# The second bias of a sparse expert layer as one stacked bfloat16 product in a later unit

## The edit

The bias is loaded sixteen times, into all 128 rows, and split into bfloat16 parts: rows 0 to 63 keep the first part, rows 64 to 95 the second, rows 96 to 127 the third. The combine weights, which exist as three bfloat16 parts already, are copied to three of the four blocks of 32 columns (the second block and the unused columns stay zero), turned by TensorE, and multiplied with the stacked bias in one bfloat16 pass per 128 tokens, in unit 4. The scatter of unit 0 opens the PSUM banks. One edge chunk moves from behind the output layer of unit 7 to behind that of unit 0.

```diff
-UNITS = [Unit(0, False, (0, 0), 0, (0, 0), (0,), (64,), 2, 1),
+UNITS = [Unit(0, False, (0, 0), 0, (0, 0), (0,), (64,), 2, 2),
...
-         Unit(7, False, (6, 7), 0, (0, 1), (0, 1), (32, 32), 3, 4)]
+         Unit(7, False, (6, 7), 0, (0, 1), (0, 1), (32, 32), 3, 3)]
...
-        be2_sb = sb("be2_sb", [EXPERTS, D])
+        be2_rows = sb("be2_rows", [P, D])
+        be2_parts = sb("be2_parts", [P, D], BF16)
+        cw_rows = sb("cw_rows", [P, NT, 4, 4, EXPERTS], BF16)
+        cw_rowsT = sb("cw_rowsT", [P, N], BF16)
...
-            load(be2_sb[:], L0_ffn_be2, "ld_be2")
...
             load_be1(0, range(4), 0)
+            for q in range(P // EXPERTS):
+                load(be2_rows[q * EXPERTS:(q + 1) * EXPERTS, :], L0_ffn_be2, "ld_be2")
...
+            g.memset(cw_rows[:], 0.0).then_inc(sig("const_sort"), 1)
...
@@ VectorE, unit(n) @@
                 if i == 0:
+                    dve.wait_ge(sig("F0_cw_parts"), 1)
                     for t in range(NT):
-                        take_cwT("F0", t, OUT)
+                        v.tensor_copy(cw_rows[:, t, 0, 0:CW_PARTS, :], cw_parts[:, t])
+                        v.tensor_copy(cw_rows[:, t, 2:4, 0:CW_PARTS, :], cw_parts[:, t].unsqueeze(1)
+                                      .broadcast_to([P, 2, CW_PARTS, EXPERTS])).then_inc(sig("F0_cw_rows"), 1)
...
@@ behind y_lo @@
+                if i == 1:
+                    dve.wait_ge(sig("F0_cw_rows"), NT + 1)
+                    v.tensor_copy(cw_rowsT[:], PS[:, GB, 0:N]).then_inc(sig("F0_cw_rows"), 1)
+                if i == 2:
+                    dve.wait_ge(sig("F0_be2_parts"), 1)
+                    v.tensor_tensor(be2_rows[2 * B:P, :], be2_rows[2 * B:P, :], be2_parts[2 * B:P, :],
+                                    ALU.subtract).then_inc(sig("F0_be2_parts"), 1)
+                if i == 3:
+                    dve.wait_ge(sig("F0_be2_parts"), 3)
+                    v.tensor_tensor(be2_parts[3 * B:P, :], be2_rows[3 * B:P, :], be2_parts[3 * B:P, :],
+                                    ALU.subtract).then_inc(sig("F0_be2_parts"), 1)
...
@@ ScalarE, unit(n), behind y_hi @@
+                if i == 1:
+                    act.wait_ge(sig("ld_be2"), 16 * (P // EXPERTS))
+                    a.activation(be2_parts[:], be2_rows[:], ACT.Copy).then_inc(sig("F0_be2_parts"), 1)
+                if i == 2:
+                    act.wait_ge(sig("F0_be2_parts"), 2)
+                    a.activation(be2_parts[2 * B:P, :], be2_rows[2 * B:P, :], ACT.Copy).then_inc(sig("F0_be2_parts"), 1)
...
@@ TensorE, scatter(i) @@
-                        ins = mm(PS[:, OUT + t, :], put[:, i % 2, t * P:(t + 1) * P], of[:], start=False,
+                        ins = mm(PS[:, OUT + t, :], put[:, i % 2, t * P:(t + 1) * P], of[:], start=i == 0 and part == 0,
...
@@ TensorE, unit(n) @@
                     weights_of(0)
-                    for t in range(NT):
-                        transpose_cw("F0", t, OUT)
                     edges(0, front)
...
                 elif n.heavy:
                     if i == 1:
-                        pe.wait_ge(sig("ld_be2"), 16)
-                        pe.wait_ge(*at("F0", "cwT", NT))
                         for t in range(NT):
-                            mm(PS[:, OUT + t, :], cwT[:, t * P:(t + 1) * P], be2_sb[:], start=True, stop=False)
+                            pe.wait_ge(sig("F0_cw_rows"), t + 1)
+                            ins = mm(PS[:, GB, t * P:(t + 1) * P], cw_rows[:, t].rearrange("p j i e -> p (j i e)"), ident_b[:],
+                                     start=True, stop=True)
+                        ins.then_inc(sig("F0_cw_rows"), 1)
+                    if i == 4:
+                        pe.wait_ge(sig("F0_cw_rows"), NT + 2)
+                        pe.wait_ge(sig("F0_be2_parts"), 4)
+                        for t in range(NT):
+                            mm(PS[:, OUT + t, :], cw_rowsT[:, t * P:(t + 1) * P], be2_parts[:], start=False, stop=False)
                     scatter(i - 1)
...
                 if i % 2 == 0:
+                    if i == 2:
+                        pe.wait_ge(sig("F0_cw_rows"), NT + 2)
                     gather(i + 1)
```

More of the change, by code:

```diff
@@ L94, in build @@
             "exp": {"F0": NT, "F1": NT, "F2": 1, "F3": NT}, "cw": dict.fromkeys(routed, NT),
-            "cwT_ps": dict.fromkeys(routed, NT), "cwT": dict.fromkeys(routed, NT),
+            "cwT_ps": dict.fromkeys(routed[1:], NT), "cwT": dict.fromkeys(routed[1:], NT),
             "out": dict.fromkeys(("G1", "F1", "F2", "G3", "F3"), NT),
@@ L548, in top2, with take_cwT @@
                 weigh(t, False)
-            def take_cwT(s, t, bank=SMALL):
+            def take_cwT(s, t):
                 dve.wait_ge(*at(s, "cwT_ps", t + 1))
-                v.tensor_copy(cwT[:, t * P:(t + 1) * P], PS[0:EXPERTS, bank + t, 0:P]).then_inc(sig("cwT"), 1)
+                v.tensor_copy(cwT[:, t * P:(t + 1) * P], PS[0:EXPERTS, SMALL + t, 0:P]).then_inc(sig("cwT"), 1)
             def take_support(s, bank=TR):
@@ L657, in _ @@
             v.tensor_copy(ids[:, 1, :], PS[:, GB, 2 * EXPERTS:3 * EXPERTS])
-            dve.wait_ge(sig("const_sort"), 7)
+            dve.wait_ge(sig("const_sort"), 8)
             done(v.tensor_scalar(slot[:], slot[:], -1.0, None, ALU.add))
@@ L1226, in logits, with transpose_cw @@
                 ins.then_inc(sig("logits"), 1)
-            def transpose_cw(s, t, bank=SMALL):
+            def transpose_cw(s, t):
                 pe.wait_ge(*at(s, "cw", t + 1))
-                turn(PS[0:EXPERTS, bank + t, 0:P], cw[:, t, :], ident[:]).then_inc(sig("cwT_ps"), 1)
+                turn(PS[0:EXPERTS, SMALL + t, 0:P], cw[:, t, :], ident[:]).then_inc(sig("cwT_ps"), 1)
             def aggregate(m, bank=TR):
```

## What the kernel has to compute

```python
gate_logits = relu(xf @ gw1 + gb1) @ gw2 + gb2
top_w, top_idx = top_k(softmax(gate_logits), 2);  top_w = softmax(top_w)
combine[token, top_idx] += top_w                    # 256 x 8
for e in range(8):
    h = gelu(xf @ we1[e] + be1[e])                  # 512 -> 1024
    y = h @ we2[e] + be2[e]                         # 1024 -> 512
    out = out + combine[:, e:e + 1] * y
```

## Where the time went without the edit

| | before |
|---|---|
| median of 3 runs | 309.4 us (308.71 to 310.65) |
| profiled execution, own time | 308.75 us |
| its span | 307.0 us |
| PE busy | 281.6 us (92%) |
| DVE busy | 149.8 us (49%) |
| ACT busy | 64.0 us (21%) |
| granted TensorE clock | 1.0 |

### Profiler output for the unedited kernel

How to read it: one execution, slowest core, us unless ns; L and a number is a source line. 1 busy time by engine, 2 the same in 40 slices (tenths; PEclk the granted TensorE clock), 3 DMA queues, 4 the chain that set the end, 5 groups by cost and what they waited for, 6 DMA issues and landing times. The chain is left out here.

```text
span 307.0 us, 4561 instructions
## 1 busy us (share of the span) xinstructions
PE 281.6 (92%) x1674; PEld 186.6 (61%) x1674; DVE 149.8 (49%) x475; ACT 64.0 (21%) x157; POOL 21.9 (7%) x61
## 2 busy tenths in 40 slices
PE   7888777799999999999999979999889989999995
PEld 6455466268536959734444763976766774555951
DVE  5997647842224323305445486534693514406521
ACT  2100246132013212302221000330440030100300
POOL 1500113000000000000000031102100201102000
PEclk9999999999999999999999999999999999999999
DMA  6799900799970694929897640000000032000001
GB/s 214 255 401 343 184 0 2 286 391 394 351 258 0 196 384 155 394 74 390 311 390 275 129 149 0 2 0 3 1 0 2 0 81 92 0 0 0 2 0 68
DMA packets 29635, 47.44 MB, mean 155 GB/s; under 512 B 11983, under 2 KB 12565, under 8 KB 29613
## 3 DMA queue, kind: packets, MB, share of 16 engines
q1 hardware_dynamic: 29612, 47.14, 44.6%
HBM read 46.61 MB, written 0.52 MB: 154 GB/s over the span
## 5 line engine op out<-in xcount | busy, mean ns | idle before, releaser
L774 DVE SCALAR_TENSOR_TENSOR y_lo<-PS,w_slot,y_hi 128x512 fp32r<-128x512 f32 x8 | 6.0, 751 | 38.7 <-ACT y_hi L1128 38.7
L1254 PE MATMUL PS<-ones 128*128 128x128 f32 x166 | 22.2, 291 | 2.1 <-POOL ident L421 2.1
L1254 PEld LDWEIGHTS PS<-ones 128*128 128x128 f32 x166 | 21.3, 205 | 3.1 <-POOL ident L421 2.1
L982 ACT ACTIVATE xnT<-PS 128x512 f32<-128x512 f32 x14 | 8.4, 597 | 69.2 <-PE PS L1199 69.2
L1416 PE MATMUL PS<-hot_dw,hot_sr 128*128 128x512 f32 x64 | 21.2, 440 | 1.2 <-DVE hot_dw L729 1.2
L1396 PEld LDWEIGHTS PS<-gathT,ring 128*128 128x128 f32 x192 | 21.9, 192 | 0.3
L1396 PE MATMUL PS<-gathT,ring 128*128 128x128 f32 x192 | 21.9, 275 | 0.0
L428 POOL TENSOR_SCALAR rstd<-mv 128x1 f32<-128x1 f32 x16 | 3.6, 222 | 250.6 <-DVE mv L494 250.6
L1522 PE MATMUL PS<-ring,hid 128*128 128x512 f32 x48 | 21.1, 592 | 0.0
L726 DVE TENSOR_SCALAR hot_sr<-iota,edge_f 128x256 fp32r<-128x256 bf16 x32 | 11.1, 347 | 20.0 <-PE PS L1416 19.8
L1471 PE MATMUL PS<-ring,gathT 128*32 128x512 f32 x160 | 18.2, 595 | 0.4 <-DVE plan L705 0.4
(11 more groups left out here) (290 smaller groups left out, 466.7 us busy)
## 6 DMA issues: line engine op xcount, KB each, us to landing
ring<-in_L_ffn_we_dram SPq DMA_DIRECT2D x16, 2048.0 KB, 13.4
ring<-in_L_ffn_W_dram SPq DMA_DIRECT2D x2, 1024.0 KB, 12.5
ring<-in_L_ffn_W_dram SPq DMA_DIRECT2D x8, 256.0 KB, 4.4
ring<-in_L_gnn_W_dram SPq DMA_DIRECT2D x1, 2048.0 KB, 10.5
be_now<-in_L_ffn_be_dram SPq DMA_DIRECT2D x20, 64.0 KB, 2.3
ring<-in_L_gnn_W_dram SPq DMA_DIRECT2D x1, 1024.0 KB, 6.2
w1g<-in_L_gnn_weight_dram SPq DMA_DIRECT2D x1, 1024.0 KB, 13.8
ring<-in_L_ffn_We_dram SPq DMA_DIRECT2D x4, 256.0 KB, 3.3
```

The lines of the kernel that those rows point to most:

```text
L1254: mm(PS[:, bank, 0:P], ones[:], ones[:], start=True, stop=True)
```

## A guess before measuring

The prediction took TensorE to bound the expert units: -1.91 + 0.13 + 0.46 = -1.32 us, then +0.46 - 0.10 for the chunk, -0.96 us in all. From 309.4 us (profiled execution nearer 308.7) it predicted 308.3 us, range 307.0 to 309.6.

## Timing with the edit

New time over old: 0.9959, so close to no change.

Over 20 runs each, the median went from 309.6 us (308.58 to 313.67) to 308.34 us (307.8 to 310.91); the ratio is 0.9959, with a 95% interval of 0.9941 to 0.9976, so 0.7 to 1.8 us faster. The forecast was 308.3 us, and -0.96 us as the sum.

What follows compares the result with a forecast made beforehand.

Steps and rivals of the forecast that it cites:

- TensorE as the limit of the stretch: Expert units: TensorE is busy for all of 62 to 139 us, so what leaves its queue there leaves the span.
- The old product: Unit 1, after the hidden layer: the second bias's four matmuls over 8 rows go, -1.91 us (75.33 to 77.24).
- The new matmuls: Two bfloat16 turns of the weights, 0.13 us a pair, and two 512-column products in unit 4, 0.46 us a pair.
- The moved edge chunk: Chunk from the end of unit 7 to unit 0: 0.46 us more there, about 0.1 us back at the end.
- What was counted as nothing: Sixteen bias loads while queue and DMA engines idle, and splitting on ScalarE and VectorE in idle time ahead of unit 4.
- the slower case: VectorE's four extra copies delay unit 0's picks, unit 7 returns nothing, unit 4 stalls: about 310.5 us; over 1% slower 0.03.
- The two old transposes: Unit 0: removing the weights' transposes gives nothing, as TensorE already waits 1.00 us behind them for VectorE's one-hot rows.
- The sum: Whole kernel: -1.32 us net for the products and turns, +0.46 and -0.10 for the chunk, together -0.96 us.

## Review

### Why the prediction was right, and where its terms were off

**The main cause.** The kernel is faster because the second bias's product takes 0.44 us of TensorE's time instead of 2.11, in a stretch in which TensorE never rests (busy for all 78 us from 62 to 140 in both profiles). The median fell by 1.26 us. Between common points of the two traces, from the turns in unit 0 to the fillers of the next layer, the expert units shortened by 1.19 us: -1.94 in unit 1 (the old product gone, less 0.17 for the two new turns of the combine weights), +0.44 in unit 4 for the new product, +0.45 for the edge chunk (matmuls for the next graph layer) moved into unit 0, -0.13 behind unit 7.

**TensorE as the limit of the stretch: right.** The forecast took TensorE to be full from 62 to 139 us, so that what leaves its queue leaves the span. The stretches between the touched places are the same to 0.01 us in both traces (37.90 and 37.90, 45.66 and 45.65), so nothing came back as a wait. With the old product moved to unit 4, and nothing else, 2.11 us left unit 1 and 2.10 came back in unit 4: the gain comes from the product's price and not from its place.

**The old product: right in kind, its size 0.2 us short.** The forecast read 1.91 us, from the start of its first matmul to the start of the scatter. Against a kernel without a product there, the stretch was 2.11 us longer: the old product starts 7.23 us behind the start of the hidden layer, where without it the scatter starts at 7.06, and the scatter's second matmul follows the first in 0.34 us instead of 0.32. A product in float32 over 128 rows cost 1.72 us where the one over 8 rows cost 2.10, so the other 0.38 us are the turn from 128 rows to 8 and back: the next weight load stood idle for 0.76 us behind the 8 rows and for 0.24 behind the 128. The change got rid of both, the passes by its type and the turn by its stack. The Trainium skill, page "FP8 and Floating Point Precision", section "TensorE Precision Notes", has true float32 take four passes through the array; the trace agrees, with 1.72 us against 0.44 for the same columns in bfloat16.

**The new matmuls: right.** The two bfloat16 products were put at 0.46 us and took 0.44; the pair of turns of the combine weights was put at 0.13 and took 0.16 to 0.17.

**The moved edge chunk: right, and it is a cost.** The forecast for the chunk moved from behind unit 7 to unit 0 was 0.46 us more in unit 0 and 0.10 less behind unit 7, where the wait for `y_lo` would bind. Measured: 0.45 more and 0.13 less. In the changed kernel's timeline of all engines `y_lo` ends at 170.55 + 0.75 = 171.30, and the scatter's weight load comes at 171.41, after the weight loads had paused for 0.49 us:

```profile
169.69 1.66 PE L1441 MATMUL PS<-hot_dw,hot_sr 128*128 128x512 f32 x6
...
170.55 0.75 DVE L782 SCALAR_TENSOR_TENSOR y_lo<-PS,w_slot,y_hi 128x512 fp32r<-128x512 f32 x1 [3.78 <-ACT y_hi L1147]
...
171.41 0.19 PEld L1433 LDWEIGHTS PS<-y_hi,put 128*128 128x128 f32 x1 [0.49 <-issue]
171.44 0.47 PE L1433 MATMUL PS<-y_hi,put 128*128 128x512 f32 x1
```

So the three chunks that are left no longer cover the wait for `y_lo`. In the kernel before, with four, `y_lo` ended at 171.88 and that load came at 172.00 with no such gap. The chunk moved alone added 0.33 us between the common points; the kernel with the new product and the chunk left behind unit 7 was 0.33 us shorter there than the changed one (its timed runs, 0.9977 of before with 0.9944 to 1.0009, can't show a difference that small).

**What was counted as nothing: right inside the expert units.** The sixteen loads, the splits and the copies: with all of the second bias left out, the expert units were 0.57 us shorter than in the changed kernel, which the turns and products alone explain. The four copies that the slower case feared took 0.31 us, and the two that they replace had taken 0.40. The two old transposes gave nothing back, as forecast; ahead of the expert units the sum lacks a loss of 0.10 us. From VectorE's first instruction to the turns of unit 0 it took 58.05 us in the kernel before and 58.00 with the old product moved, but 58.14 to 58.16 in the changed kernel and the four made from it. The difference is there by VectorE's first instruction of the second layer (32.09 to 32.14 us behind the first against 32.23 to 32.24), ahead of every place for which the forecast had a term. It is there with the sixteen loads, copies and splits left out as well; its cause stays open.

**The sum.** -0.96 us was forecast, -1.19 us measured between the points; the old product's 0.20 us is most of the difference. With the 0.10 us ahead of them it is about -1.1 us. The median's -1.26 us agrees with all of these within its interval of -0.7 to -1.8 us. That 308.3 us was met to 0.04 is luck in part: the kernel before came out 0.2 us above the 309.4 that the forecast started from, and the fall was 1.26 us instead of 1.1.

The median also holds what TensorE's clock did. Of 31 further runs of the kernel before, 16 show a mean granted clock of 0.989 or less, of the 20 runs of the changed kernel 4. Among runs at 0.994 the medians are 309.37 us (5 runs) and 308.18 (12), among those at 1.0 308.65 (9) and 307.89 (2). So at an equal clock the changed kernel is still 0.8 to 1.2 us faster; whether the change makes a dip rarer is not shown.

### What to carry to other kernels

On a full TensorE a small product is priced by its columns and its type, and few rows do not make it cheaper: here the float32 product over 8 rows cost 2.10 us, one over 128 rows 1.72, and the bfloat16 one over 128 rows 0.44. So split it into bfloat16 parts and stack them in the idle rows. Price a matmul by the stretch around it with and without it, not by its own rows, since a change in the number of rows delays the weight loads on both sides (0.09 us ahead and 0.20 behind for the bfloat16 product over 8 rows). And a filler moved out of a tail pays there only as far as the next wait allows: here 0.13 us came back for 0.45 us spent, and with the chunk left where it was the expert units were 0.33 us shorter.

### What the runs showed of the hardware

**Fewer rows can be dearer.** The bfloat16 product over 8 rows cost 0.73 us, over 128 rows 0.44 us; the float32 one 2.10 and 1.72 us. In all four the neighbours work on 128 rows. Behind the 8 rows the next weight load waited 0.42 us (bfloat16) and 0.76 us (float32, against 0.24 behind 128 rows), where among 128-row matmuls it runs while the matmul ahead of it still streams.

**What a clock dip costs depends on where it falls and how far it reaches.** In the profile of the changed kernel the granted clock was 0.59 from 52 to 55 us, a mix of TensorE's two levels, 1.2 and 2.4 GHz; the fillers and the first gather took 4.8 us there, against 3.2 before. Ahead of it TensorE had waited 2.11 us for VectorE, but so it had in the kernel before, at a full clock. The window of 52 to 55 us in the changed kernel (length, then busy time and count of PE, PEld, DVE, ACT and POOL, the granted clock, DMA share, GB/s):

```profile
52.00:55.00 3.00, 3.00 (x18) 3.00 (x18) 2.64 (x14) 1.55 (x3) 0.00 (x0) 0.59 0.00 0
```

The next thing on the path was VectorE's one-hot rows, for which TensorE waited 1.00 us in the kernel before and not at all here. So this dip cost nothing: from VectorE's first instruction to the turns of unit 0 it took 58.15 us, as in the four kernels made from this one (58.14 to 58.16), whose clock was full there. A longer dip in the same place was not free. With the chunk alone moved the clock was 0.50, the lower level, from 52 to 58 us, and the turns came after 59.02 us instead of 58.05. Far behind the expert units, with the product alone moved, it was 0.93 from 260 to 264 us and 0.65 from 264 to 268. Eight matmuls took 5.40 us there, against 3.70 in the kernel before: 1.70 of the 2.4 us by which that profile is longer.

**The start moves by some tenths of a microsecond.** VectorE's first instruction waits for the list of edge targets. In one profile each it started at 3.17, 3.24 and 3.25 us in the three kernels with the old product, and at 3.18, 3.20, 3.38, 3.42 and 3.55 us in the changed kernel (the last of these) and the four made from it. So 0.38 us between two spans can come from there alone; whether the change makes a late start likelier was not tried.
